# First input by two queues, a third-tile input buffer, and new orders in the first and last tiles of a fused retention and FFN kernel

**Profiler page.** One profiled execution on the slowest core, in us unless ns is written; L12 is line 12 of the kernel. 1 busy time (PEld: TensorE's weight loads), 2 busy tenths in 40 slices (PEclk: granted clock), 3 DMA queues, 4 the chain that ended last, 5 costly groups with the idle time before them and its releaser, 6 DMA issues.

```text
span 456.4 us, 7941 instructions
## 1 busy us (share of the span) xinstructions
PE 436.2 (96%) x2292; PEld 365.1 (80%) x2292; DVE 359.7 (79%) x1074; ACT 328.3 (72%) x593; POOL 220.2 (48%) x198
## 2 busy tenths in 40 slices
PE   7789899999999999999999999999999999999893
PEld 6677678888888888888888888888888888887682
DVE  4778898878788887878888787888878787887525
ACT  2656577777777777777877777787777778767662
POOL 1586264444726445463634446363454635354342
PEclk9999999999999999999999999999999999999998
DMA  8200001001010100101010010101001010100101
GB/s 297 84 1 24 1 24 42 29 3 46 24 47 23 39 29 0 46 23 46 23 46 23 0 46 23 46 23 46 23 0 53 18 48 1 47 1 0 48 0 50
DMA packets 20262, 15.88 MB, mean 35 GB/s; under 512 B 1040, under 2 KB 17808, under 8 KB 19984
## 3 DMA queue, kind: packets, MB, share of 16 engines
q1 hardware_dynamic: 19664, 15.21, 10.0%
q10 hardware_dynamic: 576, 0.41, 0.4%
HBM read 7.48 MB, written 4.19 MB: 26 GB/s over the span
## 4 chain that ended last, share of the span: by engine, by line
PE 85%; DVE 4%; POOL 3%; issue 3%; ACT 2%; DMA 1%; POOLq 0%; DVEq 0%; SPq 0%; ACTq 0%
PE ps_h L1073 47%; PE ps_z L1073 17%; PE ps_z L997 3%; PE ps_att L1029 3%; PE ps_att L1051 3%; PE ps_att L1040 3%; PE ps_z L1010 2%; PE ps_att L1042 2%; PE ps_att L1019 2%; PE ps_att L997 1%; POOL w_hi L339 1%; ACT ha_hi L485 1%; DMA x_in<-in_x 1%; POOL xs L416 1%; DVE h_a L760 1%
## 5 line engine op out<-in xcount | busy, mean ns | idle before, releaser
L497 ACT ACTIVATE h_g<-ps_h,scales 128x512 f32<-128x512 f32 x127 | 87.3, 687 | 56.1 <-PE ps_h L1073 55.6
L325 POOL TENSOR_TENSOR hc_lo<-h_g,hc_hi 128x512 fp32r<-128x512 f32 x47 | 60.6, 1289 | 101.0 <-ACT hc_hi L499 73.1
L1073 PE MATMUL ps_h<-hb_hi,w_hi 128*128 128x512 f32 (+1 forms) x256 | 101.9, 398 | 2.8 <-ACT hc_hi L499 2.8
L1073 PE MATMUL ps_h<-ha_hi,w_hi 128*128 128x512 f32 x256 | 101.9, 398 | 0.0
L1073 PE MATMUL ps_h<-ha_lo,w_hi 128*128 128x512 f32 x256 | 100.6, 393 | 0.8 <-DVE ha_lo L677 0.8
L1073 PE MATMUL ps_h<-hb_lo,w_hi 128*128 128x512 f32 (+1 forms) x256 | 99.4, 389 | 0.0
L319 POOL TENSOR_TENSOR rstd<-var_eps,neg_half 128x4 f32<-128x4 f32 x63 | 63.8, 1012 | 35.5 <-DVE var_eps L674 32.4
L677 DVE TENSOR_TENSOR ha_lo<-h_a,ha_hi 128x512 fp32r<-128x512 f32 x61 | 54.0, 886 | 18.6 <-ACT ha_hi L485 18.6
L325 POOL TENSOR_TENSOR hb_lo<-h_g,hb_hi 128x512 fp32r<-128x512 f32 x48 | 61.8, 1288 | 12.4 <-ACT hb_hi L499 11.2
L485 ACT ACTIVATE ha_hi<-h_a 128x512 fp32r<-128x512 f32 x64 | 40.7, 636 | 27.2 <-DVE h_a L760 27.2
L1073 PEld LDWEIGHTS ps_h<-hb_hi,w_hi 128*128 128x128 f32 x256 | 48.2, 188 | 12.8 <-ACT hc_hi L499 3.7
(11 more groups left out here) (171 smaller groups left out, 755.3 us busy)
## 6 DMA issues: line engine op xcount, KB each, us to landing
x_in<-in_x SPq DMA_DIRECT2D x15, 256.0 KB, 2.8
x_late<-x SPq DMA_DIRECT2D x15, 256.0 KB, 2.4
out<-result SPq DMA_DIRECT2D x15, 256.0 KB, 2.6
w_raw<-in_ffn_w SPq DMA_DIRECT2D x2, 1024.0 KB, 8.7
w_raw<-in_ffn_w SPq DMA_DIRECT2D x1, 512.0 KB, 5.7
x_in<-in_x SPq DMA_DIRECT2D x2, 128.0 KB, 3.2
w_raw<-in_ffn_w SPq DMA_DIRECT2D x1, 256.0 KB, 9.6
out<-result SPq DMA_DIRECT2D x2, 128.0 KB, 3.1
```

The lines of the kernel that those rows point to most:

```text
L325: nc.gpsimd.tensor_tensor(lo[:, m, :], h_g[m][:], hi[:, m, :].bitcast(F32), ALU.subtract).then_inc(lo_done, 1)
L497: nc.scalar.activation(h_g[m][:], ps_h[m % 2][:], ACT.Gelu, scale=s_m).then_inc(done, 1)
L1073: return nc.tensor.matmul(out, w, half if exact else half.bitcast(F32), start=start, stop=stop)
```

**Old kernel.**

- median of 3 runs: 457.82 us (456.97 to 457.92)
- time of the profiled execution: 458.15 us
- span of the profiled execution: 456.4 us
- TensorE (PE) busy: 436.2 us, 96% of the span
- VectorE (DVE) busy: 359.7 us, 79%
- ScalarE (ACT) busy: 328.3 us, 72%
- GpSimd (POOL) busy: 220.2 us, 48%
- TensorE busy in 0 to 10, 10 to 20, 20 to 30 us: 6.73, 8.16, 7.59 us
- TensorE busy in 30 to 40, 40 to 50, 50 to 60 us: 9.50, 9.57, 8.91 us
- TensorE busy in 70 to 80 and 380 to 410 us: 10.00 us of every 10 us
- TensorE busy in 410 to 420, 420 to 430, 430 to 440 us: 9.37, 8.25, 10.00 us

**Computes.**

```python
def attn(x):
    q = einsum('bsh,oh->bso', x, Wq) + bq
    k = einsum('bsh,oh->bso', x, Wk) + bk
    v = einsum('bsh,oh->bso', x, Wv)
    scores = einsum('bqh,bkh->bqk', q, k) * D      # D[i, j] = 0.96875 ** (i - j) for i >= j, else 0
    return einsum('bqk,bkh->bqh', scores, v)

def ffn(x):                                        # tlin(x, w, s) = einsum('bsi,oi->bso', x, w) * s
    h = silu(tlin(x, w1_w, w1_s)) * tlin(x, w2_w, w2_s)
    h = gelu(tlin(h, h1_w, h1_s))
    h = gelu(tlin(h, h2_w, h2_s))
    return tlin(h, w3_w, w3_s)

x = x + layernorm(attn(layernorm(x)))
x = x + layernorm(ffn(layernorm(x)))
```

**Modification.**

- The two halves of the first tile's input are issued by SyncE and ScalarE; the attention weights are then loaded on SyncE's queue.
- TensorE's eight warm-up products on the table become eleven products on zeros, which wait for constants and no input.
- The third tile's input has a buffer `x_third` and is loaded behind the first piece of the weights. ScalarE normalises it instead of GpSimd, its statistics are taken in parts between other work of VectorE, and its transposes, queries and outer products take other places and banks.
- The order of the weight rounding on GpSimd, and of the second tile's `retained`, `values` and `state_chain`, is another. In `first_body` two of the four `ha_low` go from VectorE to GpSimd.
- In `without_attention` ScalarE's `ffn_normed` and GpSimd's `residual2` of the tile before go to `last_body`, VectorE's `x2T_low` goes ahead of the variances, and GpSimd waits for `x2_done`.
- In `last_body` VectorE's normalisation of the FFN of the tile before comes ahead of the last `hc_lo` parts, and GpSimd adds that residual behind them.

```diff
--- before.py
+++ after.py
...
         x_in = [sb(f"x_in{b}", [P, CHUNKS, P]) for b in range(2)]
+        x_third = sb("x_third", [P, CHUNKS, P])
         xs = [sb(f"xs{b}", [P, CHUNKS, P]) for b in range(2)]
...
-        THIRD_BANKS = dict(x=ps_z[0][1], y=ps_z[0][1], outer=ps_z[0][0], scores=ps_z[1][1], r=ps_att[0], attn=ps_att[1])
+        THIRD_BANKS = dict(x=ps_h[0], y=ps_z[0][1], outer=ps_z[0][0], scores=ps_z[1][1], r=ps_att[0], attn=ps_att[1])
...
             return isinstance(tile[0], int) and tile[0] * 2 + tile[1] == number
+        def x_of(tile):
+            return x_third if is_number(tile, 2) else x_in[tile[1]]
...
             t0, t1 = (0, 0), (0, 1)
-            for h in range(2):
-                part = slice(2 * h, 2 * h + 2)
-                sp.dma_start(x_in[0][:, part, :], x_tiles[0][:, part, :]).then_inc(x0_in[h], 16)
+            sp.dma_start(x_in[0][:, 0:2, :], x_tiles[0][:, 0:2, :]).then_inc(x0_in[0], 16)
+            sp.dma_start(attn_w[:], attn_w_dram).then_inc(attn_in, 16)
             load(t1)
...
                 sp.dma_start(w_raw[:, lo:hi], ffn_w_dram[:, lo:hi]).then_inc(w_in[i], 16)
-            load((1, 0))
+                if i == 0:
+                    sp.dma_start(x_third[:], x_tiles[2]).then_inc(x_third_in, 16)
             keep_x1(t0)
...
+            def ha_low(tile, m):
+                wait(pool, ha_hi_done, count(tile, K, m + 1))
+                nc.gpsimd.tensor_tensor(ha_lo[:, m, :], h_a[m % 2][:], ha_hi[:, m, :].bitcast(F32), ALU.subtract).then_inc(ha_lo_done, 1)
             def residual2(tile):
...
                 inverse_root(after(ahead2), 0)
+                ha_low(ahead1, 0)
                 gelu_low(tile, 0, 2)
+                ha_low(ahead1, 1)
                 gelu_low(tile, 1, 2)
...
                 inverse_root(ahead1, 2)
+                wait(pool, x2_done, count(ahead1))
                 gelu_low(tile, 0, 1)
...
                 inverse_root(behind, 3)
-                residual2(behind)
                 gelu_low(tile, 0, 2)
...
             def last_body(tile):
+                behind = before(tile)
                 gelu_low(tile, 0, 1)
+                residual2(before(behind))
                 gelu_low(tile, 1, 1)
...
                 gelu_low(tile, 0, 2)
+                inverse_root(behind, 3)
                 gelu_low(tile, 1, 2)
-                inverse_root(before(tile), 3)
-                residual2(before(tile))
+                pool.wait_ge(hc_lo_last, count(tile) + 1)
+                residual2(behind)
...
             inverse_root(t0, 1)
-            w_rounded(1, range(4))
+            inverse_root((1, 0), 0)
+            w_rounded(1, range(2))
             inverse_root(t0, 2)
             wait(pool, x2_done, count(t0))
-            w_rounded(2, range(3))
-            t2 = (1, 0)
-            inverse_root(t2, 0)
-            wait(pool, ln_rstd[0], count(t2))
-            wait(pool, r_ps, count(t0))
-            for c in range(CHUNKS):
-                last = nc.gpsimd.tensor_scalar(xs[0][:, c, 0:P - 1], x_in[0][:, c, 0:P - 1], mean_var[:, 0, c, 0:1],
-                                               rstd[:, 0, c:c + 1], ALU.subtract, ALU.mult)
-            last.then_inc(xs_done, 1)
+            w_rounded(1, range(2, 4))
+            w_rounded(2, range(4))
+            w_rounded(3, (0,))
             for m in range(K - 1):
-                pool.wait_ge(ha_hi_done, m + 1)
-                nc.gpsimd.tensor_tensor(ha_lo[:, m, :], h_a[m % 2][:], ha_hi[:, m, :].bitcast(F32), ALU.subtract).then_inc(ha_lo_done, 1)
-            w_rounded(2, (3,))
-            w_rounded(3, (0,))
+                ha_low(t0, m)
             steps(first_body, body, without_attention, last_body, pool.Fori)
...
                 q, b = tile
-                wait(act, xs_bias, count(tile) - 3)
+                wait(act, xs_bias, count(tile) - 2)
                 wait(act, r_ps, count((q - 1, b)))
                 for c in range(CHUNKS):
-                    last = nc.scalar.activation(xs[b][:, c, 0:P - 1], x_in[b][:, c, 0:P - 1], ACT.Identity,
+                    last = nc.scalar.activation(xs[b][:, c, 0:P - 1], x_of(tile)[:, c, 0:P - 1], ACT.Identity,
                                                 bias=neg_mr[:, 0, c:c + 1], scale=rstd[:, 0, c:c + 1])
...
                 ahead1, ahead2 = after(tile), after(after(tile))
-                for m in range(K):
-                    gelu(tile, m, 1)
+                gelu(tile, 0, 1)
+                y_copied(ahead2)
+                gelu(tile, 1, 1)
+                gelu(tile, 2, 1)
+                gelu(tile, 3, 1)
                 r_copied(ahead2)
...
                 gelu(tile, 0, 2)
+                tanh_half(ahead1, 2)
                 silu_rounded(ahead1, 1)
-                tanh_half(ahead1, 2)
-                silu_rounded(ahead1, 2)
                 gelu(tile, 1, 2)
                 tanh_half(ahead1, 3)
+                silu_rounded(ahead1, 2)
                 gelu(tile, 2, 2)
...
                 tanh_half(ahead1, 1)
-                ffn_normed(behind)
                 silu_rounded(ahead1, 0)
+                tanh_half(ahead1, 2)
+                silu_rounded(ahead1, 1)
                 gelu(tile, 0, 2)
-                silu_rounded(ahead1, 1)
-                tanh_half(ahead1, 2)
                 silu_rounded(ahead1, 2)
...
             def last_body(tile):
-                for m in range(K):
+                behind = before(tile)
+                gelu(tile, 0, 1)
+                ffn_normed(before(behind))
+                for m in range(1, K):
                     gelu(tile, m, 1)
-                ffn_scaled(before(tile))
+                ffn_scaled(behind)
                 for m in range(K - 1):
...
+            act.dma_start(x_in[0][:, 2:4, :], x_tiles[0][:, 2:4, :]).then_inc(x0_in[1], 16)
             act.dma_start(table[:, 0:C_TRI], table_dram[:, 0:C_TRI]).then_inc(table_in, 16)
-            act.dma_start(attn_w[:], attn_w_dram).then_inc(attn_in, 16)
             act.dma_start(table[:, C_TRI:C_COLS], table_dram[:, C_TRI:C_COLS]).then_inc(tri_in, 16)
...
             act.wait_ge(half_s1_done, 1)
+            xs_normed((1, 0))
             first_x2T(0)
             first_x2T(1)
-            r_copied(t1)
+            xsT_copied((1, 0))
             tanh_half(t0, 0)
...
             tanh_half(t0, 2)
-            xsT_copied((1, 0))
+            r_copied(t1)
             silu_rounded(t0, 1)
...
             silu_rounded(t0, 3)
-            y_copied((1, 0))
             steps(first_body, body, without_attention, last_body, act.Fori)
...
-                wait(dve, x_loaded[b], (q + b) * 16)
+                wait(dve, x_loaded[b], (q + 1) * 16 if b else (q - 1) * 16)
                 token_stats(tile, 0, lambda c: x_in[b][:, c, :])
...
                 x2T_low(ahead1)
-                dve.wait_ge(xs_done, count(ahead2))
                 x_stats(after(ahead2))
                 silu_gate(ahead1, 0)
...
                 silu_times(ahead1, 1)
-                ha_low(ahead1, 0)
                 xs_scaled_mean(after(ahead2))
-                ha_low(ahead1, 1)
                 silu_gate(ahead1, 2)
                 silu_times(ahead1, 2)
-                ha_low(ahead1, 2)
                 attn_stats(ahead2)
...
                 silu_times(ahead1, 3)
+                dve.wait_ge(ha_lo_done, count(ahead1, K, 2))
+                ha_low(ahead1, 2)
                 residual1(ahead2)
...
                 x2_normed(ahead1)
-                ffn_stats(behind)
+                ffn_token_stats(behind)
                 x2T_low(ahead1)
-                ffn_bias(behind)
+                variances(behind, 3)
                 gelu_low(tile, K - 1, 1)
...
                 ha_low(ahead1, 0)
-                ha_low(ahead1, 1)
                 silu_gate(ahead1, 2)
                 silu_times(ahead1, 2)
+                ha_low(ahead1, 1)
                 ha_low(ahead1, 2)
+                ffn_bias(behind)
                 silu_gate(ahead1, 3)
...
                 ffn_stats(behind)
+                dve.wait_ge(ln_rstd[3], count(behind))
+                dve.wait_ge(result_done, count(before(behind)))
+                for c in range(CHUNKS):
+                    last = nc.vector.tensor_scalar(ffn_n[:, c, :], ps_ffn[:, chunk(c)], mean_var[:, 3, c, 0:1],
+                                                   rstd[:, 3, c:c + 1], sub, mult)
+                last.then_inc(ffn_n_done, 1)
...
                     lo_part(hc_lo[:, K - 1, half(h)], h_g[K - 1][:, half(h)], hc_hi[:, K - 1, half(h)], hc_lo_last)
-                dve.wait_ge(ln_rstd[3], count(behind))
-                dve.wait_ge(result_done, count(before(behind)))
-                for c in range(CHUNKS):
-                    last = nc.vector.tensor_scalar(ffn_n[:, c, :], ps_ffn[:, chunk(c)], mean_var[:, 3, c, 0:1],
-                                                   rstd[:, 3, c:c + 1], sub, mult)
-                last.then_inc(ffn_n_done, 1)
...
-            def half_stats(i, arrived, values, source):
```

(77 more changed lines are left out.)

**Estimate beforehand.** TensorE was taken to bound the middle, so only its idle time in the first 60 us and last 45 us could be won: 0.4 + 2.2 + 1.3 + 0.1 = 4.0 us, from 457.8 to 453.8 us, range 451.8 to 456.2 us.

**After the run.** The kernel now needs 1.0% less time.

| | before | after |
|---|---|---|
| median, runs timed together | 457.87 us (456.97 to 458.13, 4 runs) | 453.13 us (452.16 to 454.27, 4 runs) |
| ratio to before | | 0.990 (0.9873 to 0.9927) |
| span of the profiled execution | 456.4 us | 452.5 us |
| time of the profiled execution | 458.15 us | 454.27 us |

By the medians the change makes the kernel 4.7 us faster, by the interval of the ratio 3.3 to 5.8 us. Its four executions fall in two pairs, 452.16 and 452.17 us at a mean granted clock of 0.994, and 454.1 and 454.27 us at 0.990 and 0.989. The profiled one is of the second pair.

The account below looks back on a forecast made before the run.

Parts of the forecast that it names:

- First tiles, 2.2 us: Opening tiles: third tile's normalisation moves to ScalarE and orders change; 2.2 us of 3.8 us of TensorE waits gained.
- the other waits, 2.3 us: First tiles: TensorE's waits of 1.3 us for y and 1.0 us for the masked scores, set by the tiles' orders.
- the strongest case against the forecast: Third tile's added work cancels filling, last tile stalls 1.9 us, first tiles wait 1 us more: 458.8 us; slower 0.05.
- Second last and last tile, 1.3 us: ScalarE's normalisation moves to the last tile, x2T_lo goes ahead of the variances: 1.9 us gained less 0.6 us.
- a stall in the last tile: Last tile: ScalarE now normalises between two GELUs; 0.6 us taken off for a possible stall.
- The start, 0.4 us: First input issued by two engines: the second half's 0.44 us issue leaves the path to the first statistics; 0.4 us.
- The tail, 0.1 us: After the last product: hardly changes, 0.1 us gained.

Follow-up runs that it names:

- the start, with TensorE's gap behind it filled: Kernel before with the first input issued by two engines, warm-up on zeros, eight idle products in TensorE's waits; 456.44 us against 457.9 us, ratio 0.9970.
- the first tiles: Kernel before with only `x_third`, its normalisation on ScalarE and the first two tiles' new orders; 455.71 us against 457.9 us, ratio 0.9967.
- the end: Kernel before with only the new orders of the second last and last tiles; 456.75 us against 457.9 us, ratio 0.9977.
- all of them gave together with the gap filled: Changed kernel with eight idle products ahead of the second tile's queries and score blocks; 452.98 us against 457.97 us for the kernel before, ratio 0.9890.

**Why the prediction was right in its sum, and which terms were off.**

The forecast was 453.8 us, from 0.4 us gained at the start, 2.2 us in the first tiles, 1.3 us in the second last and last tiles, and 0.1 us behind them. Measured were 453.13 us in a first set of runs and 454.13 us in a second, where the kernel before took 457.87 and 457.9 us.

**The main cause.** The kernel is faster because three chains outside the steady middle became shorter, each by itself. By the stretches of the traces the first outer products come 1.2 us earlier (mean of five traces with the new start, 9.5 us, against three without, 10.65 us). From the first tanh to the second last tile it takes 2.3 us less (1.1 us up to the first GELU, 1.2 us behind it). From the FFN transposes of the second last tile to those of the last it takes 1.6 us less, 26.1 against 27.7 us. That is 5.1 us. In the executions in which TensorE's clock falls to its lower level between 18 and 26 us, 2.5 us of it are lost again. Put alone into the kernel before, the parts gave 1.5 us in the median (the start, with TensorE's gap behind it filled), 2.2 us (the first tiles) and 1.15 us (the end). The sum, 4.8 us, agrees with the 5.0 us that all of them gave together with the gap filled. These medians hold one thing more: of 29 executions of the kernel before that were timed beside the parts, 4 have a mean granted clock of 0.987 or less and 12 one of 0.991 or 0.992, while all 16 executions with a gap filled have 0.993 or more. So part of the 1.5 and 5.0 us may be falls of the clock that the kernel before has in executions of which there is no trace. The stretches, read from traces with and without the fall, do not hang on it.

**First tiles, 2.2 us: right in its size, in part by luck.** The step said that moving the third tile's normalisation from GpSimd to ScalarE ends TensorE's wait for it, 1.5 us, and that the other waits, 2.3 us, lose 0.7 us net. Of the single waits that it named, that of 1.5 us for `xs` vanished and that of 1.3 us for `y` stayed. That of 1.0 us for the masked scores vanished as well, but one of 0.9 us for the branch's flag came in its place, and the stretch up to the first tanh, where these stand, did not change (14.7 us with either order). So the other two waits gave nothing. The rest of the gain came behind the first tanh, from what had not been counted: a wait of 1.1 us for the second layer's GELU in `first_body` went, and one of 0.6 us for `ha_lo`, which GpSimd now computes in part, came. From 26 to 60 us the waits listed for TensorE fell from 3.3 to 1.3 us in all, and the stretches show 2.3 us. That the first stretch did not change also means that the added statistics and normalisation of the third tile delayed the first tile by nothing, where the strongest case against the forecast had feared such a delay. That case's 458.8 us also leaves out the 0.5 us of the start and the tail; with them it is 458.3 us.

**Second last and last tile, 1.3 us: right in its mechanism, too small.** ScalarE's normalisation no longer stands ahead of the GELU in the second last tile, and TensorE's waits fell from 2.3 to 0.2 us. The step took off 0.6 us for a stall in the last tile. There is such a place on the chain, where ScalarE normalises for 1.4 us between two GELUs at 428 us, but TensorE's idle time from 420 to 440 us is 0.36 us in all. The end measured 1.6 us: the 0.6 us for the stall was the term that was off.

**The start, 0.4 us: the term that was mis-sized, by 0.8 us.** It was sized as the issue of one transfer, 0.44 us. The row that it was read from, at 0.73 us, is the issue of the first half; that of the second began behind it, at 1.23 us, and is of about the same length. The timeline shows what VectorE got. Before:

```profile
5.04 0.49 DVE L899 BATCH_NORM_STATS2 stats<-x_in 128x6 f32<-128x128 f32 x2 [1.10 <-DMA x_in<-in_x]
5.78 0.38 DVE L669 BATCH_NORM_AGGREGATE mean_var<-stats 128x2 f32<-128x6 f32 x4 [0.26 <-DVE stats L899]
```

After:

```profile
3.40 0.87 DVE L912 BATCH_NORM_STATS2 stats<-x_in 128x6 f32<-128x128 f32 x4 [2.31 <-DMA x_in<-in_x]
4.64 0.38 DVE L680 BATCH_NORM_AGGREGATE mean_var<-stats 128x2 f32<-128x6 f32 x4 [0.36 <-DMA table<-in_table]
```

Before, VectorE waited another 1.10 us for the second half, which was issued as ScalarE issued the table and the attention weights. After, the four statistics run without a break and the table, now issued behind the input, is what lands last. The aggregation starts 0.75 us earlier in the mean (4.75 us in five traces with the new start, 5.5 us in three without). The Trainium skill, "DMA: Bandwidth & Descriptors", section "Issuing engines are not separate DMA queues", says that starting DMAs from several engines saves only the sequencer's time to start them. That would be the 0.44 us that the issue took here; the traces show 0.75 us, but the order of the transfers changed as well, and the two were not tried apart, so no run here tests that rule by itself. The other 0.4 us come behind the aggregation, most of them from the first transposes to the outer products, which take 2.2 us in all five traces with the warm-up on zeros, and 2.5, 2.7 and 2.2 us in the three without. In the two longer ones TensorE's products there still took 0.21 us for each pass of 128x128, against 0.11 us in the others. The warm-up was not put in without the two issues, so that it is the cause is not shown apart.

**The step that was missing: TensorE's clock, 2.5 us.** With the start 1.6 us earlier, TensorE's waits for `xsT` and `y` of the second tile (0.6 and 1.3 us, with two instructions in 2 us) were followed by a granted clock of 0.50, and the way from the outer products to the first tanh took 17.16 us and not 14.7. With eight products on the identity put into these waits the clock stayed at 1.00 and the stretch was back at 14.68 us, in the changed kernel; in the kernel before with only the new start it went from 17.20 to 14.71 us. All 16 executions with these products have a mean granted clock of 0.993 or more; of the 20 without them (the changed kernel and the kernel before with only the new start) 14 have 0.992 or less, 8 of them 0.990 or less. So with the new start the idle time of TensorE is what the fall hangs on, and the longer stretch is its price. The Trainium skill, "TensorE: Matmul & The Clock Gate", section "Part 1: The HAM clock gate (the "warmup" mystery)", says that "the default state is throttled, and activity releases the throttle", and the traces with the gap filled agree. Why some executions of one kernel fall and others do not is not shown: the trace of the kernel before has the same waits and a clock of 1.00, and the kernel before with only the new orders of the first tiles has three executions of ten at a mean clock of 0.987 to 0.990. That section says that the window in which the monitor behind the clock watches TensorE is free-running and is not reset when a kernel starts. That would make it a matter of chance; no run here shows it.

So the forecast of 4.0 us came out near the measured 4.7 and 3.8 us because the start and the end were counted 1.1 us too small, while the fall of the clock, not foreseen, takes back 2.5 us in part of the executions. These errors point in opposite directions, and that they cancel is luck.

**The tail, 0.1 us: nothing.** From the last transposes to the issue of the last stores it takes 12.53 or 12.54 us in all eight traces (the kernel before, the changed one twice, each part alone, and the two with the gap filled), although VectorE's normalisation of the tile before comes earlier in it. Before, it stood between the last rounding rest and the last statistics:

```profile
446.78 0.42 DVE L677 TENSOR_TENSOR hc_lo<-h_g,hc_hi 128x256 fp32r<-128x256 f32 x1 [0.33 <-ACT hc_hi L581]
447.12 1.36 DVE L884 TENSOR_SCALAR ffn_n<-ps_att,mean_var,rstd 128x128 f32<-128x128 f32 x4
448.59 0.89 DVE L970 BATCH_NORM_STATS2 stats<-ps_z 128x6 f32<-128x128 f32 x4
```

After, VectorE waits there for TensorE's last layer:

```profile
443.64 0.42 DVE L688 TENSOR_TENSOR hc_lo<-h_g,hc_hi 128x256 fp32r<-128x256 f32 x1 [0.33 <-ACT hc_hi L592]
445.45 0.89 DVE L997 BATCH_NORM_STATS2 stats<-ps_z 128x6 f32<-128x128 f32 x4 [1.38 <-PE ps_z L1264]
```

From the rest to the statistics it is 1.81 us in both, so what was moved had filled a wait.

**What to carry to other kernels.**

A sum of waits that end tells more than the time of one run: compare the two traces by stretches between the same events, as each stretch of a fixed order repeats to some tenths of a microsecond while the landing of the last stores alone varied by 1.3 us here. When a start is made shorter, look for the next gap of the matmul engine behind it; a few products that nothing waits for, put into the gap, can be worth more than the start itself (2.5 us against 1.2 us here, in the executions whose clock would fall). Size the gain of an earlier transfer by when its reader stops waiting, and by which transfer lands last then, not by the time of its issue.

**What the runs showed of the hardware.**

- A gap in TensorE's work from 16 to 18 us was followed by a granted clock of 0.50 for some 6.8 us (worked out from the windows of 2 us) in all three traces that have the new start and leave the gap open, and in neither of the two that fill it; in the three traces with the start of before the gap is open too, and the clock stayed at 1.00.
- In the first microseconds products ran at half speed while the column of the granted clock read 1.00: in the changed kernel the 22 passes of the warm-up on zeros (two for each of the eleven products) took 4.63 us, 0.21 us each, where passes of the same size take 0.11 us from 8 us on.
- The last two stores took from 3.4 to 4.8 us from their issue to the end of the span, and followed no part of the change.
